# Attention with a gated feed-forward branch on one core: who adds, splits and gates in the last twenty steps, and where the last six tiles are loaded

**Profiler page.** How to read it: one execution, slowest core, us unless ns; L and a number is a source line. 1 busy time by engine, 2 the same in 40 slices (tenths; PEclk the granted TensorE clock), 3 DMA queues, 4 the chain that set the end, 5 groups by cost and what they waited for, 6 DMA issues and landing times.

```text
span 1654.7 us, 28807 instructions
## 1 busy us (share of the span) xinstructions
PE 1590.4 (96%) x10801; PEld 736.2 (44%) x10801; DVE 1118.1 (68%) x2457; ACT 939.3 (57%) x1941; POOL 1135.0 (69%) x587
## 2 busy tenths in 40 slices
PE   6899998989999999999999999999999999998987
PEld 4545554534444443544444444444444434343433
DVE  6574545559877877877687777767776777675016
ACT  4355342326575776667576766656675656564641
POOL 2223334106994999499689949895989599797962
PEclk9999999989999999999999999999999999999999
DMA  5454453451013101310311032124213312212135
GB/s 200 159 167 174 140 178 106 123 166 28 33 30 103 36 30 39 78 42 27 105 37 37 19 98 93 62 68 113 80 43 93 104 64 68 82 35 65 52 115 191
DMA packets 118594, 143.96 MB, mean 87 GB/s; under 512 B 8612, under 2 KB 84408, under 8 KB 118456
## 3 DMA queue, kind: packets, MB, share of 16 engines
q1 hardware_dynamic: 118456, 142.12, 27.7%
HBM read 84.16 MB, written 57.67 MB: 86 GB/s over the span
## 4 chain that ended last, share of the span: by engine, by line
PE 57%; POOL 16%; DVE 2%; issue 2%; DMA 1%; ACT 0%; SPq 0%; POOLq 0%; ACTq 0%; DVEq 0%
POOL acc L1339 14%; PE o_ps L1145 12%; PE mx_ps L107 12%; PE st_ps L1109 11%; PE ff_ps L1210 7%; PE ff_ps L1194 6%; PE mx_ps L1163 4%; PE mx_ps L1179 3%; PE st_ps L1112 2%; PE mx_ps L1159 1%; DVE mx L117 1%; POOL s_tl L1345 1%; POOL o L1350 1%; DMA gt<-gate 1%; POOL y L1359 0%
## 5 line engine op out<-in xcount | busy, mean ns | idle before, releaser
L1271 ACT ACTIVATE w<-st_ps 128x512 f32<-128x512 f32 (+1 forms) x1152 | 596.0, 571 | 376.5 <-PE st_ps L1109 205.7
L1339 POOL TENSOR_TENSOR acc<-acc,w 128x2048 f32<-128x2048 f32 x152 | 688.9, 4532 | 6.2
L117 DVE TENSOR_REDUCE mx<-mx_ps 128x1 f32<-128x512 f32 x752 | 502.6, 685 | 132.3 <-PE mx_ps L107 124.3
L107 PE MATMUL mx_ps<-kb,qc 96*128 96x512 f16 (+2 forms) x1232 | 423.0, 353 | 6.2 <-PEq L258 5.2
L1109 PE MATMUL st_ps<-qc,kb 98*128 98x512 f16 (+3 forms) x1280 | 355.8, 351 | 15.6 <-ACT w L1271 15.4
L1145 PE MATMUL o_ps<-w,vq 128*32 128x512 f32 (+3 forms) x2560 | 294.1, 541 | 0.0
L115 DVE CUSTOM_DVE_ANT_0 mx_ps<-mx_ps,mask_qk 128x128 f32<-128x128 f32 x480 | 235.7, 495 | 56.6 <-PE mx_ps L107 53.9
L1345 POOL TENSOR_TENSOR s_tl<-q,s_hd 128x256 f16<-128x256 f32 x160 | 107.1, 673 | 166.2 <-ACT s_hd L1300 166.1
L107 PEld LDWEIGHTS mx_ps<-kb,qc 96*128 96x128 f16 x1232 | 117.7, 97 | 216.3 <-DVE mx L117 68.3
L1109 PEld LDWEIGHTS st_ps<-qc,kb 98*128 98x128 f16 x1280 | 118.5, 99 | 169.3 <-ACT w L1271 99.5
L1194 PE MATMUL ff_ps<-xf,fc_T 128*128 128x256 f16 x1280 | 189.7, 273 | 0.0
(11 more groups left out here) (145 smaller groups left out, 1830.0 us busy)
## 6 DMA issues: line engine op xcount, KB each, us to landing
xin<-in_L_attn_X SPq DMA_DIRECT2D x8, 1024.0 KB, 7.0
qk_split<-qk_head SPq DMA_DIRECT2D x64, 128.0 KB
qk_split<-qk_tail SPq DMA_DIRECT2D x64, 128.0 KB
v_split<-v SPq DMA_DIRECT2D x32, 256.0 KB, 4.1
qc<-qk_split SPq DMA_DIRECT2D x32, 256.0 KB, 3.9
vq<-v_split SPq DMA_DIRECT2D x16, 512.0 KB, 5.0
xf<-xf_split SPq DMA_DIRECT2D x16, 512.0 KB, 3.8
gate<-g SPq DMA_DIRECT2D x32, 256.0 KB, 2.1
```

The lines of the kernel that those rows point to most:

```text
L107: return nc.tensor.matmul(bank[:, 0:w], q[0:96, h, i * P:(i + 1) * P], k[0:96, h, 0:w], start=True, stop=True)
L117: return nc.vector.tensor_reduce(mx[:, k % 2, c, JT * h + i:JT * h + i + 1], bank[:, 0:w], AX.X, ALU.max)
L1271: nc.scalar.activation(w32[:, n % W_RING, h, 0:cols], st_ps[:, (HQ * n + h) % 3, 0:cols], ACT.Exp, scale=SCALE).then_inc(s_exp, 1)
L1339: nc.gpsimd.tensor_tensor(acc[:], first[:], w32[:, n % W_RING], ALU.add).then_inc(s_add, 1)
```

**Old kernel.**

| what | value |
|---|---|
| median of 3 runs | 1658.87 us |
| the profiled execution's own time | 1656.52 us |
| its span | 1654.7 us |
| TensorE matmul busy | 1590.4 us (96%) |
| VectorE busy | 1118.1 us (68%) |
| ScalarE busy | 939.3 us (57%) |
| GpSimd busy | 1135.0 us (69%) |

**Computes.**

```python
# x: (2, 2048, 512); 16 heads of 32; hidden width 1280
xn = layernorm(x)
Xn = layernorm(xn) * ln_g + ln_b
Q, K, V = (split_heads(Xn @ W + b) for W, b in ((Wq, bq), (Wk, bk), (Wv, bv)))
A = softmax(causal(Q @ K.T / sqrt(32)))            # 32 units of batch and head
s = merge_heads(A @ V) @ Wo + bo
h = square(relu(xn @ ternarize(w_fc).T))
g = silu(h @ ternarize(w_proj).T)
out = x + s * g
```

**Patch.** From step 268 on VectorE makes the sums (`add`), the normalisation (`normalise`) and the second half of the split of the attention output (`output_tail`), which GpSimd made before; GpSimd keeps `square_tail`. VectorE also finishes tiles 16 to 23 (`LATE` 16 for 24). Tiles 26 to 29 load `x` and gate into buffers that are free by then (`xf`, `r32`, `q32`, `s_hd`, `s_tl`); tiles 30 and 31 take their gate from `g32`, where it was made, and their `x` in `xt`. These loads are issued together at step 288.

```diff
-LATE = 24
+LATE = 16
+OWN = 26
+QUIET = step_of_round(NR - 1) + 1
...
+        def tile_x(i):
+            return own_x[i - OWN] if OWN <= i < OWN + 4 else xt[:, i % 2]
+        def tile_gate(i):
+            if i < OWN:
+                return gt[:, i % 2]
+            return own_g[i - OWN] if i < OWN + 4 else g32[:, OUT_TILE[i] % 2]
...
+                def load_own_tile(i):
+                    b, j = divmod(OUT_TILE[i], QB)
+                    if i == OWN:
+                        sp.wait_ge(s_f2, 2 * BLOCKS)
+                        sp.wait_ge(s_sl, HT * BLOCKS)
+                    if i >= OWN + 4:
+                        finished(OWN - 2 + i % 2)
+                    sp.dma_start(tile_x(i), x[b, j * P:(j + 1) * P, :]).then_inc(ld_own[i - OWN], 16)
+                    if i < OWN + 4:
+                        a, t = BLOCK_ORDER.index(OUT_TILE[i] // 2), OUT_TILE[i] % 2
+                        sp.wait_ge(st_g[t], 16 * (a + 1))
+                        sp.dma_start(tile_gate(i), gate_dram[OUT_TILE[i]]).then_inc(ld_own[i - OWN], 16)
...
-                        if OUT_AT[n - 2] + 2 < NT:
+                        if OUT_AT[n - 2] + 2 < OWN:
                             load_tile(OUT_AT[n - 2] + 2)
+                    if n == N:
+                        for i in range(OWN, NT):
+                            load_own_tile(i)
...
-                        if 0 < parts[0][0] < summed_keys(g):
+                        if 0 < parts[0][0] < summed_keys(g) and n + 1 < QUIET:
                             add(n + 1)
...
-                    if n in SETTLED:
+                    if n in SETTLED and n < QUIET:
                         normalise(SETTLED[n])
-                    if n in TAIL_AT:
+                    if n in TAIL_AT and n < QUIET:
                         output_tail(TAIL_AT[n])
...
-                        dve.wait_ge(ld_t[i % 2], 32 * (i // 2 + 1))
-                        nc.vector.tensor_tensor(y[:, i % 3], y[:, i % 3], gt[:, i % 2], ALU.mult).then_inc(s_gated, 1)
+                        if i < OWN:
+                            dve.wait_ge(ld_t[i % 2], 32 * (i // 2 + 1))
+                        else:
+                            dve.wait_ge(ld_own[i - OWN], 32 if i < OWN + 4 else 16)
+                        if i >= OWN + 4:
+                            dve.wait_ge(s_ga, 2 * BLOCKS)
+                        nc.vector.tensor_tensor(y[:, i % 3], y[:, i % 3], tile_gate(i), ALU.mult).then_inc(s_gated, 1)
...
+                def add(n):
+                    k, g, parts, _ = ITEMS[n]
+                    dve.wait_ge(s_exp, HQ * n + HQ)
...
+                    nc.vector.tensor_tensor(acc[:], first[:], w32[:, n % W_RING], ALU.add).then_inc(s_add, 1)
+                def normalise(k):
...
+                def output_tail(k):
...
+                        if part == 0 and QUIET <= n + 1 < N and 0 < ITEMS[n + 1][2][0][0] < summed_keys(ITEMS[n + 1][1]):
+                            add(n + 1)
+                        if part == 0 and n in SETTLED and n >= QUIET:
+                            normalise(SETTLED[n])
+                        if part == 4 and n in TAIL_AT and n >= QUIET:
+                            output_tail(TAIL_AT[n])
                         if part == 4 and n in OUT_AT:
                             biased(OUT_AT[n])
```

More of the change, by code:

```diff
@@ L943, in attend_block @@
         y = sb("y", [P, 3, D], F32)
+        own_x = [t[:].rearrange(shape).bitcast(F32)[:, D * e:D * (e + 1)] for t, shape, e in
+                 ((xf, "p t k n -> p (t k n)", 0), (xf, "p t k n -> p (t k n)", 1))] + [t[:].rearrange("p e n -> p (e n)") for t in (r32, q32)]
+        own_g = [t[:].rearrange("p m n -> p (m n)").bitcast(F32)[:, D * e:D * (e + 1)] for t in (s_hd, s_tl) for e in range(2)]
+        def tile_x(i):
[4 more added lines that the diff above has]
+            return own_g[i - OWN] if i < OWN + 4 else g32[:, OUT_TILE[i] % 2]
         st_ps = ctx.enter_context(nc.psum_tensor("st_ps", [P, 3, G], F32))
@@ L968, in attend_block @@
         s_f2, s_e, s_ga = sem("s_f2"), sem("s_e"), sem("s_ga")
+        ld_own = [sem(f"ld_own{i}") for i in range(OWN, NT)]
         s_y2, s_y3, s_gated, s_last = sem("s_y2"), sem("s_y3"), sem("s_gated"), sem("s_last")
@@ L1424, in biased @@
                         dve.wait_ge(s_taken, e + 1)
-                        dve.wait_ge(ld_t[i % 2], 32 * (i // 2 + 1))
-                        nc.vector.tensor_tensor(y[:, i % 3], y[:, i % 3], gt[:, i % 2], ALU.mult).then_inc(s_gated, 1)
-                        dve.wait_ge(s_gated, i - LATE + 1)
-                        nc.vector.tensor_tensor(y[:, i % 3], y[:, i % 3], xt[:, i % 2], ALU.add).then_inc(s_last, 1)
+                        if i < OWN:
[5 more added lines that the diff above has]
+                        nc.vector.tensor_tensor(y[:, i % 3], y[:, i % 3], tile_gate(i), ALU.mult).then_inc(s_gated, 1)
+                        dve.wait_ge(s_gated, i - LATE + 1)
+                        nc.vector.tensor_tensor(y[:, i % 3], y[:, i % 3], tile_x(i), ALU.add).then_inc(s_last, 1)
+                def add(n):
+                    k, g, parts, _ = ITEMS[n]
+                    dve.wait_ge(s_exp, HQ * n + HQ)
+                    if parts[0][0] == 1:
+                        dve.wait_ge(s_turn, TURN["sums", k - 1] + 1)
+                        first = w32[:, (n - 1) % W_RING]
+                    else:
+                        dve.wait_ge(s_add, ADDED[n] - 1)
+                        first = acc
+                    nc.vector.tensor_tensor(acc[:], first[:], w32[:, n % W_RING], ALU.add).then_inc(s_add, 1)
+                def normalise(k):
+                    dve.wait_ge(s_rec, 4 * k + 4)
+                    dve.wait_ge(s_oc, k + 1)
+                    nc.vector.tensor_tensor(o32[:, k % 2], o32[:, k % 2], den[:, k % 2], ALU.mult).then_inc(s_on, 1)
+                def output_tail(k):
+                    dve.wait_ge(s_oh, k + 1)
+                    nc.vector.tensor_tensor(o_hl[:, k % 2, 1], o32[:, k % 2], o_hl[:, k % 2, 0], ALU.subtract).then_inc(s_ol, 1)
                 def gate(a, t):
```

**Predicted.** The prediction took GpSimd's sums to set the pace from the last maxima to about 1587 us. Gains of 9.6 us idle time, 2 us slow stretches and 2 us at the end made about 14 us: 1645 us, range 1639 to 1652.

**Outcome.** Run time stayed within half a per cent, down by 0.42%.

The changed kernel takes 1650.84 us, the median of 7 runs (1647.75 to 1653.46), against 1658.87 us before (7 runs, 1655.78 to 1659.37). The ratio is 0.9958, with an interval from 0.9943 to 0.9973. The medians differ by 8.0 us; the prediction had 14. The profiled execution took 1651.32 us, with a span of 1649.5 us.

A forecast was written before the change was run, and what follows sets the result against it.

The forecast's parts named there:

- 9.6 us of idle time: TensorE's waits of 2.55 and 7.08 us behind ScalarE, before about 1587 us, were to go, saving 9.6 us.
- GpSimd sets the pace from the last maxima to about 1587 us: There GpSimd makes twelve sums of 4.53 us, nine in one group with 0.3 us idle before them; VectorE is nearly idle.
- ScalarE gets a weight buffer back only after its sum: Before about 1587 us, GpSimd's sums hold ScalarE's weight buffers, and TensorE stands 2.55 and 7.08 us behind ScalarE.
- The smaller wait that vanished: Smaller waits that vanish should pay for the first sum, now ahead of VectorE's last rounds of maxima; no size given.
- Another 2 us from slow stretches: Behind both TensorE waits, slow stretches (eight products in 1.87 us instead of 1.00) were to go, saving another 2 us.
- A sum takes at most 3.2 us on VectorE: A 128x2048 sum, estimated from 0.79 us per 128x512 operation; twelve sums, eight tiles and the splits fit on VectorE.
- At the end 2 us: From the end of tile 24's projection, gate loads leave the path: 25.5 us where 27.5 us run, 2 us more gained.
- VectorE, in order, lets splits wait behind a tile and its sums: Slower case: ScalarE's ring fills, each of twelve steps loses over a microsecond more than GpSimd cost, about 1665 us; chance 0.06.

**Why the prediction was right in direction and too high in size.**

The kernel got faster by 8.0 us by the medians (1658.87 to 1650.84), and by 5.3 us by the two traces, from the last moment at which the two kernels are alike (VectorE's copy of group 28's denominators, near 1519.4 us) to the end. The largest term, 2.4 us between the moments at which VectorE takes output tiles 19 and 20 from PSUM, is where TensorE's long wait lies, and its main cause is the place of one short operation, the normalisation of query group 29. ScalarE makes its exponentials in order behind the step that rounds the normalised output of that group, and this step waits for the normalisation. Before, the normalisation stood in GpSimd's queue behind an output tile and a sum of 4.49 us, and ended 13.6 us after tile 19 was taken; ScalarE waited 7.56 us, and TensorE 7.08. In the changed kernel it stands on VectorE, behind the same tile and two sums of 2.3 us, and ends after 10.4 us; ScalarE waits 4.36 us and TensorE 3.88. That shows in two runs, beside which the kernel before took 1656.93 us. With only the normalisation and the second half of the split of the attention output moved to VectorE, and all sums left on GpSimd, the kernel took 1643.89 us, less than with the whole change; there the normalisation ended 4.9 us after tile 19, and TensorE's long wait was gone. With the whole change, but the normalisation right behind the reciprocals and the sums at the ends of the steps, it took 1646.21 us, and the long wait was gone. These two do not differ beyond their spread. In both the operation also met no sum on the other of the two engines; with the whole change but the sums back on GpSimd it met one, took 2.48 us for 0.68, and left TensorE a wait of 2.49 us.

The time fell inside the stated range of 1639 to 1652 us, near its upper end, and that is in part luck: the largest term of the sum, 9.6 us of idle time, rested on a wait that the kernel did not have; TensorE's waits fell by 5.8 us in all (12.55 to 6.71), and for other reasons.

Point by point:

- *GpSimd sets the pace from the last maxima to about 1587 us, and VectorE is nearly idle.* That GpSimd was full and VectorE idle held: from 1530 us on VectorE was busy for 1.4 to 4.2 us of each 20 us, and GpSimd for over 19. But what GpSimd held up was not what was named.
- *ScalarE gets a weight buffer back only after its sum, and TensorE waits behind that.* This is the step that failed. ScalarE's list of waits in the kernel before has no exponential that waits for a sum; it has 9.2 us in the rounding step, waiting for the normalisation (1.64 us ahead of TensorE's wait of 2.55, 7.56 ahead of that of 7.08). With the sums put back on GpSimd in the changed kernel the time was 1648.94 us, no more than with them on VectorE (1650.84). With the sums as the only change it was 1652.87 us, for 1656.91 of the kernel before beside it: they counted as work ahead of the normalisation, and ScalarE still waited 6.46 us for it. The prediction looked at which engine was full, and at who released TensorE, but not at what ScalarE itself had waited for.
- *So 9.6 us of idle time go.* This followed from the step before, and it was not so. Of 7.08 us, 3.88 stayed. The other wait, 2.55 us, went, but the first sum, now ahead of the last maxima on VectorE, made the wait for the joined maxima 2.83 us where it was 1.29. The smaller wait that vanished, 1.63 us, did pay for that, as the prediction had it; before the change ScalarE had waited 1.82 us there for the second half of a square, which stood behind a sum in GpSimd's queue. With only the normalisation and the split moved this wait was 0.3 us, so it did not need the sums to move. Up to tile 19 the kernel gained 1.7 us, from there to tile 20 2.4 us.
- *Another 2 us from slow stretches.* Not gained: both waits that are left, 2.83 and 3.88 us, have a slow stretch behind them, eight products in 1.87 us instead of 1.00.
- *A sum takes at most 3.2 us on VectorE.* It took 2.3 us. (The 0.79 us that this was worked out from is the busy time of one operation; its waits are listed beside it, as idle time.) That the work fits was right: VectorE was busy for 15.6 of the 20 us from 1570 to 1590. It was the order that cost.
- *At the end 2 us.* By the two traces the term was 1.2 us: 26.3 us from tile 24 to the end, where the prediction had 25.5 (its three parts, 10, four times 2.71 and 5, add up to 25.8). Other traces allow more: the end took 24.9 to 26.4 us in the four kernels with the new loads, and 27.5 to 28.8 in the three without. The gate loads left the path as forecast, but VectorE then waited 1.51 us for the store of tile 24. Tile 24 was done at 1625.4 us; its store was issued at 1631.16 us, because SyncE's queue had the loads of tiles 26 to 31 ahead of it, the last of which waits for tile 25. With the loads as the only change the end fell by 2.5 us, to 24.9, and the kernel took 1652.19 us, for 1656.93 of the kernel before beside it.
- *VectorE, in order, lets splits wait behind a tile and its sums.* This was named as the way to a slower kernel. It happened, and the wait of 3.88 us is its price, but GpSimd's queue had cost more. The 1665 us named for it do not follow from over a microsecond in each of twelve steps, which would be above 1670.

The line of VectorE that shows the wait at the end, in the changed kernel:

```profile
1636.37 0.75 DVE L1451 SCALAR_TENSOR_TENSOR y<-mx_ps,out_scale,out_bias 128x512 f32<-128x512 f32 x1 [1.51 <-DMA out<-y]
```

What stays open is how much more than 1.7 us a better order would give ahead of tile 19. No kernel was run in which the join of the maxima comes ahead of the first sum and the normalisation right behind the reciprocals.

**What to carry to other kernels.**

When TensorE waits for ScalarE, look at what ScalarE was waiting for one instruction earlier in its own order, and then at what stood ahead of that in the queue of the engine that made it; here one operation of 0.7 us decided, not the twelve sums of 4.5 us. Move the operation that others wait for, put it straight behind its operands, and leave bulk work where it delays nobody: that gave 0.9922 of the time before (1643.89 us), where moving everything gave 0.9958 (1650.84). Before moving work between VectorE and GpSimd, ask what the other of the two runs at that time.

**What the runs showed of the hardware.**

VectorE and GpSimd held each other up in operations that both read two operands from SBUF. A normalisation of 0.68 us on VectorE took 2.48 us beside a sum on GpSimd, with the end just behind that of the sum, and a split 4.86 us; a normalisation of 1.26 us on GpSimd took 3.30 us beside sums on VectorE. The profile books this as busy time of the slowed instruction, not as a wait, so a list of waits does not show it; it is found by comparing one instruction's duration with others of its shape. The reciprocals, with one operand, took 3.38 us for four, whatever GpSimd did. The Trainium skill, on the page "SBUF — State Buffer", section "SBUF: two separate sides", says that the two engines share a pair of ports as "an exclusive lock, not a bandwidth split", and counts a VectorE operation with two SBUF inputs among those that need it. The trace agrees: the instruction that came second ended only after the first had ended.

TensorE's clock after a wait can be read from two kernels. From 1570 to 1590 us, in the changed kernel and then in the one with the sums back on GpSimd (busy us of PE, PEld, DVE, ACT, POOL; clock, DMA):

```profile
1570.00:1590.00 20.00, 16.12 (x94) 6.19 (x92) 15.56 (x13) 10.14 (x23) 2.25 (x2) 0.83 0.23 79
```

```profile
1570.00:1590.00 20.00, 17.51 (x120) 7.79 (x122) 13.81 (x9) 11.54 (x27) 18.47 (x6) 1.00 0.24 79
```

With the sums back TensorE had waited 2.49 us in that stretch, its granted clock stayed at 1.00, and eight products right behind the wait took 0.99 us. In the changed kernel, with a wait of 3.88 us there, the clock was 0.83 over the stretch and 0.52 from 1582.1 to 1588.2 us, close to the lower of its two levels (1.2 of 2.4 GHz), and the eight products took 1.87 us. So the wait in the changed kernel cost more than its own length: from tile 19 to tile 20 it took 25.8 us, 6.8 more than the 19.0 us of the two kernels without a long wait there, and 3.9 us of these are the wait.

The length of the waits alone does not tell whether the clock falls. With the sums back TensorE waited 1.87 and 1.97 us near 1531 and 1535 us; from 1536 to 1540 us the clock was 0.57, and eight products took 1.88 us by the timeline. With only the normalisation and the split moved the waits there were 1.88 and 1.97 us, the clock stayed at 1.00, and the eight products took 1.06 us. From the copy of group 28's denominators to tile 19 the two took 52.3 and 50.7 us. What decides it stays open.
